# Five-layer recurrent tanh stack: layer 4's weights prepared later, high passes of both halves ahead of the low ones

## The diff under test

Layer 4's row guards and row scale factors are computed on VectorE ahead of the first split, and GpSimd scales layer 4's rows ahead of the factors of the tanh. Its transposes, its high part and its low part move to a later stage, and with them the columns shared by all rows and the second chunk's `x`. In layers 2 to 4 every product does the high passes of both output halves and then the low passes of both (`LOW_LAST = TOTAL`, so in every wave). In the first wave of a chunk `t_hi` is computed from the unshifted target in one operation, and the shift of the target in place comes behind it. The small bias product moves into the first product of layer 0.

```diff
-            row_guards(4)
+            scale_rows(4)
             pool.wait_ge(row_pow_done, 2)
...
             layer_factors(LEAST)
-            scale_rows(4)
...
                     if c == 0 and k == 0:
+                        product_bias()
                         transpose_matrix(1)
...
-                for o in range(HB):
+                def high_passes(o):
...
+                def low_passes(o):
                     if o == 0:
                         pe.wait_ge(split_done[l - 1], splits_until(l - 1, m))
...
+                for o in range(HB):
+                    high_passes(o)
+                    if n >= LOW_LAST:
+                        low_passes(o)
+                if n < LOW_LAST:
+                    for o in range(HB):
+                        low_passes(o)
...
                         first_product()
-                        transpose_matrix(4)
...
                     if (s, l) == (1, 2):
+                        transpose_matrix(4)
+                    elif (s, l) == (1, 3):
                         shared_columns(1)
                         pe.wait_ge(u_done, HB)
                         transpose_x(1)
-                    elif (s, l) == (1, 3):
+                    elif (s, l) == (2, 2):
                         shared_columns(2)
...
                         high_part(1)
-                        weight_high(4)
                         act.wait_ge(back_done, 2)
...
                     elif s == 2 and l == 1:
+                        weight_high(4)
+                        high_part(2)
+                        act.wait_ge(back_done, BACKS)
+                    elif s == 2 and l == 2:
+                        tanh_columns(1)
+                    elif s == 2 and l == 3:
+                        tanh_columns(2)
                         act.wait_ge(xT_mm, 2)
                         x_high()
-                        tanh_columns(1)
-                        act.wait_ge(back_done, BACKS)
-                    elif s == 2 and l == 3:
-                        tanh_columns(2)
...
             row_maxima(4)
+            row_guards(4)
+            row_ups(4)
...
                     dve.wait_ge(tanh_done[1], o + 1)
+                    nc.vector.tensor_scalar(t_hi[1][:, 0, o, :], t, h_col[:, 0, o:o + 1], T_UP[0], ALU.add,
+                                            ALU.mult).then_inc(first_hi, 1)
+                row_powers(2, 4)
+                for o in range(HB):
+                    dve.wait_ge(first_hi, o + 1)
+                    t = tgt[1][:, 0, o, :]
                     nc.vector.tensor_scalar(t, t, h_col[:, 0, o:o + 1], None, ALU.add).then_inc(first_add, 1)
                     dve.wait_ge(first_add, o + 1)
-                    nc.vector.tensor_scalar(t_hi[1][:, 0, o, :], t, T_UP[0], None, ALU.mult).then_inc(first_hi, 1)
-                for o in range(HB):
-                    dve.wait_ge(first_hi, o + 1)
...
                         split_first()
-                        row_ups(4)
-                        row_powers(2, 4)
                         weight_low(3)
...
                     elif (s, l) == (2, 3):
-                        x_low(1)
                         column_input(2)
                         column_step(2)
+                        x_low(1)
...
-                    if (s, l) == (1, 1):
+                    if (s, l) == (1, 2):
                         weight_low(4)
```

More of the change, by code:

```diff
@@ L28, in leaky_tanh_stack @@
     HI_ON_DVE = 1
+    LOW_LAST = TOTAL
     HEAD_AT = LAST - 1
@@ L364, in transpose_x, with product_bias @@
                 last.then_inc(xT_mm, 1)
+            def product_bias():
+                pe.wait_ge(bias_ready, 1)
+                for o in range(HB):
+                    for k in range(HB):
+                        last = nc.tensor.matmul(ps[:, BIAS_BANK, A_BIAS_AT + o:A_BIAS_AT + o + 1],
+                                                w_full[:, k, o * P:(o + 1) * P], bias[:, 0, k:k + 1],
+                                                start=(k == 0), stop=(k == HB - 1))
+                last.then_inc(a_mm, 1)
             def product_t0(c):
@@ L409, in _ @@
                     transpose_x(0)
-            pe.wait_ge(bias_ready, 1)
-            for o in range(HB):
[L412 to L416, removed]
             product_t0(0)
@@ L637, in _ @@
                         keep_u(c)
-                    if l == 2 and s > HI_ON_DVE and 0 < i < WAVES1 and s < TOTAL:
+                    if l == 2 and s > HI_ON_DVE + 1 and 0 < i < WAVES1 and s < TOTAL:
                         high_part(s)
@@ L808, in split @@
                         dve.wait_ge(tanh_done[l], HB * m + o + 1)
+                        last = nc.vector.tensor_scalar(t_hi[l][:, parity, o, :], t[:, o, :], h_col[:, l - 1, o:o + 1],
+                                                       T_UP[0], ALU.add, ALU.mult)
+                    last.then_inc(hi_part[l], 1)
+                    dve.wait_ge(hi_part[l], splits_until(l, m))
+                    for o in range(HB):
                         last = nc.vector.tensor_scalar(t[:, o, :], t[:, o, :], h_col[:, l - 1, o:o + 1], None, ALU.add)
@@ L811, in split @@
                     dve.wait_ge(first_done, (n // WAVES) * (LAST - 1) + l - 1)
-                if high_here:
+                if high_here and w > 0:
                     nc.vector.tensor_scalar(t_hi[l][:, parity], t, T_UP[w], None, ALU.mult).then_inc(hi_part[l], 1)
@@ L900, in _ @@
                         last_sum(c)
-                    if (s, l) == (1, 1):
+                    if (s, l) == (1, 2):
                         weight_low(4)
-                    elif (s, l) == (1, 2):
+                    elif (s, l) == (2, 1):
                         column_input(1)
```

## What the kernel has to compute

```
x_emb = x @ W_in.T + b_in
Wsc = Ws * scales[:, None, None]
h = zeros(L, 2048, H)
repeat 30 times:
    pre = concatenate([x_emb[None], h[:-1]])
    tgt = tanh(einsum('lbi,loi->lbo', pre, Wsc) + bs[:, None, :])
    h = 0.5 * h + 0.5 * tgt
y = h[-1] @ W_head.T + b_head
```

## Where the time went without the edit

| | before |
|---|---|
| time, median of 3 (lowest, highest) | 858.89 us (858.81, 859.00) |
| profiled execution's own time | 858.79 us |
| span of the profiled execution | 857.0 us |
| mean granted TensorE clock | 0.995 |
| TensorE busy | 843.2 us (98%) |
| ScalarE busy | 722.6 us (84%) |
| VectorE busy | 675.8 us (79%) |
| GpSimd busy | 9.7 us (1%) |
| chain of waits, TensorE's share | 97% |

### One profiled run, no edit

How to read it: one execution, slowest core, us unless ns; L and a number is a source line. 1 busy time by engine, 2 the same in 40 slices (tenths; PEclk the granted TensorE clock), 3 DMA queues, 4 the chain that set the end, 5 groups by cost and what they waited for, 6 DMA issues and landing times.

```text
span 857.0 us, 11071 instructions
## 1 busy us (share of the span) xinstructions
PE 843.2 (98%) x4047; PEld 394.7 (46%) x4047; DVE 675.8 (79%) x754; ACT 722.6 (84%) x996; POOL 9.7 (1%) x29
## 2 busy tenths in 40 slices
PE   8899999999999999999999999999999999999996
PEld 6444444444444444444444444444444444444443
DVE  6698778777897877777888878778798878778876
ACT  4589989898888989989798898989878898898984
POOL 2100000000000000000000000000000000000000
PEclk9999999999999999999999999999999999999998
DMA  4000000000000000000000000000000000000000
GB/s 133 26 1 0 1 2 1 1 0 1 1 1 13 1 0 1 1 1 25 1 1 1 13 2 1 0 1 1 1 1 0 11 3 1 1 1 0 1 1 13
DMA packets 6365, 5.63 MB, mean 7 GB/s; under 512 B 412, under 2 KB 6312, under 8 KB 6312
## 3 DMA queue, kind: packets, MB, share of 16 engines
q1 hardware_dynamic: 6144, 4.92, 1.8%
q10 hardware_dynamic: 168, 0.01, 0.0%
HBM read 3.88 MB, written 1.05 MB: 6 GB/s over the span
## 4 chain that ended last, share of the span: by engine, by line
PE 97%; DVE 1%; issue 1%; ACT 1%; POOL 0%; POOLq 0%; DVEq 0%; ACTq 0%
PE ps L223 32%; PE ps L230 31%; PE ps L225 31%; PE ps L477 1%; PE ps L362 0%; PE ps L396 0%; ACT tgt L593 0%; POOL wn_rows L284 0%; PE ps L405 0%; PE ps L336 0%; DVE g L852 0%; ACT t L530 0%; DVE t_lo L815 0%; DVE g L841 0%; DVE t_lo L685 0%
## 5 line engine op out<-in xcount | busy, mean ns | idle before, releaser
L593 ACT ACTIVATE tgt<-ps,bias,back 128x512 f32<-128x512 f32 x616 | 462.0, 776 | 98.0 <-PE ps L230 96.4
L815 DVE SCALAR_TENSOR_TENSOR t_lo<-tgt,t_hi 128x1024 f16<-128x1024 f32 x307 | 376.1, 1225 | 155.6 <-ACT t_hi L611 148.2
L223 PE MATMUL ps<-t_hi,w_hi 128*128 128x512 f16 x1248 | 473.8, 380 | 2.7 <-ACT tgt L593 1.4
L225 PE MATMUL ps<-t_hi,w_lo 128*128 128x512 f16 x1248 | 473.7, 380 | 0.0
L230 PE MATMUL ps<-t_lo,w_hi 128*128 128x512 f16 x1248 | 371.0, 379 | 0.3 <-DVE t_lo L815 0.3
L223 PEld LDWEIGHTS ps<-t_hi,w_hi 128*128 128x128 f16 x1248 | 122.3, 98 | 150.3 <-issue 4.0
L230 PEld LDWEIGHTS ps<-t_lo,w_hi 128*128 128x128 f16 x1248 | 122.1, 98 | 148.4 <-DVE t_lo L815 0.8
L225 PEld LDWEIGHTS ps<-t_hi,w_lo 128*128 128x128 f16 x1248 | 122.2, 98 | 146.0 <-issue 0.8
L813 DVE TENSOR_SCALAR t_hi<-tgt 128x1024 f16<-128x1024 f32 x211 | 144.8, 686 | 2.0 <-ACT tgt L593 1.7
L593 ACT ACTIVATE tgt<-u_sb,bias 128x512 f32<-128x512 f32 x184 | 121.7, 711 | 0.0
L841 DVE SCALAR_TENSOR_TENSOR g<-tgt,g 128x1024 f32<-128x1024 f32 x99 | 120.6, 1218 | 0.6 <-ACT tgt L593 0.6
(11 more groups left out here) (91 smaller groups left out, 153.0 us busy)
## 6 DMA issues: line engine op xcount, KB each, us to landing
x_rows<-in_r_x_dram SPq DMA_DIRECT2D x4, 512.0 KB, 3.6
w_rows<-in_L_rec_Ws_dram SPq DMA_DIRECT2D x5, 256.0 KB, 5.6
out_dram<-y_sb SPq DMA_DIRECT2D x4, 256.0 KB, 2.2
w_in_rows<-in_L_rec_W_in_dram SPq DMA_DIRECT2D x1, 256.0 KB, 4.3
head_rows<-in_L_rec_W_head_dram SPq DMA_DIRECT2D x1, 128.0 KB, 5.5
b_head_all<-in_L_rec_b_head_dram SPq DMA_DIRECT2D x1, 64.0 KB, 5.2
w_scale<-in_L_rec_scales_dram ACTq DMA_DIRECT2D x1, 2.5 KB, 3.4
bias_rows<-in_L_rec_b_in_dram ACTq DMA_DIRECT2D x1, 1.0 KB
```

Of the source, the lines that this page charges most:

```text
L223: nc.tensor.matmul(out, weights_hi[:, k, cols], moving_hi[:, k, :], start=(start and k == 0), stop=False, skip_group_check=True)
L225: nc.tensor.matmul(out, weights_lo[:, k, cols], moving_hi[:, k, :], start=False, stop=False, skip_group_check=True)
L593: nc.scalar.activation(tgt[l][:, parity, o, :], source, ACT.Tanh, bias=bias[:, 1 + l, o:o + 1], scale=scale).then_inc(tanh_done[l], 1)
L815: nc.vector.scalar_tensor_tensor(out=t_lo[l][:, parity], in0=t, scalar=T_UP[w], in1=t_hi[l][:, parity], op0=ALU.mult, op1=ALU.subtract).th ...
```

## A guess before measuring

The prediction took TensorE to bound the kernel from about 45 us on. An opening gain of 5.05 us, less 0.8 us for a tanh wait and 0.85 us in the tail, gave -3.4 us: 855.5 us, range 853.7 to 857.4.

## Timing with the edit

About level: a run takes 0.33% less time than it did.

| | before | after |
|---|---|---|
| time, median of 20 (lowest, highest) | 859.62 us (858.68, 861.47) | 856.66 us (856.25, 858.77) |
| ratio, 95% interval | | 0.9967 (0.9959 to 0.9975), about 2.8 us faster |
| span of the profiled execution | 857.0 us | 854.6 us |
| TensorE busy | 843.2 us (98%) | 841.8 us (99%) |
| ScalarE busy | 722.6 us (84%) | 714.5 us (84%) |

The account below looks back on a forecast made before the run.

Parts of the forecast that it names:

- The clock: Opening, behind the gaps: 11 matmuls took 3.95 us instead of 2.33; with the gaps mostly closed the clock stays up, gaining 1.62 us.
- the opening's gain: Opening: TensorE's idle gaps of 1.98 and 1.45 us and 1.62 us of slow passes go, 5.05 us before 0.8 comes back.
- a tanh half: Opening: the wait for one tanh half (0.78 us) stays, as the next product accumulates into its bank; some 0.8 us back.
- the earlier start in VectorE's queue and the later bias product: Opening: the earlier start in VectorE's queue and the later bias product were claimed to about cancel.
- The tail: Last target: its first half starts behind four high passes of the second half, delaying VectorE's chain; a loss of 0.85 us.
- The rival of a late ScalarE: Later products: ScalarE 0.36 us late at each of 36 accumulator rescales, 13 us in all, ending at 868.5 us; slower 0.05.
- The order in the middle: Middle, TensorE always busy: the new order costs and saves nothing by itself; twelve passes stay twelve.

## Review

### Why the prediction was right, and which term was too small

**The main cause.** The kernel got faster because preparing layer 4's weights left the chain that leads to layer 2's first target. Before, TensorE waited 1.98 us for GpSimd's scaled rows and 1.45 us for the target behind them, and ran the next passes at a granted clock near one half. With layer 4's preparation alone put back, the changed kernel had both gaps again (1.98 and 1.45 us) and took 860.33 us in its lowest run, where the changed kernel took 856.25: 4.1 us, more than the whole gain. With only the order of passes put back it took 854.64, 4.0 us below the kernel before (858.68). Whether GpSimd's earlier scaling or the later transposes would do it alone was not tried.

**The clock.** The forecast took 1.62 us for slow passes that would speed up with the gaps closed: 11 matmuls in 3.95 us, where 11 x 0.212 = 2.33 us would do. This held. With the gaps of the kernel before filled by 14 matmuls that nobody reads, the stretch behind them ran at 1.00 and was 1.63 us shorter, though the chain through GpSimd and ScalarE kept its times. The two levels, 1.00 and 0.50 in the windows, are 2.4 GHz and 1.2 GHz: passes start 0.2155 us apart at the one and 0.42 to 0.43 us apart at the other. The Trainium skill, "TensorE: Matmul & The Clock Gate", section "Wait — 56ns, not 53.3ns?", gives 215.7 and 426.7 ns for back-to-back matmuls of 512 columns; the traces agree with both.

**What was expected to be left of the opening's gain.** The forecast put 0.8 us back for a tanh half that the next product must wait for, so 4.25 us net. The opening won 4.32 us: 4.77 us from layer 1's first product to layer 4's, less 0.45 us ahead of layer 1. (Layer 4's first product starts only 3.93 us earlier, because the execution traced after the change began 0.39 us later.) That the sizes agree is partly luck. The wait for the tanh half is 0.59 us in the trace. Two more, of 0.23 and 0.73 us, were missed: the low part of the first split is finished later, since VectorE now shifts the target behind the early high part. Against them two later waits of the kernel before, 0.33 us for a high part and 0.32 us for a low part, went away, and these were not in the forecast either. Where it let the earlier start in VectorE's queue and the later bias product cancel, it was right: a wait of 0.41 us ahead of layer 2's first product went away, and the 0.45 us ahead of layer 1, where the bias product now stands among the first products, came in.

**The tail: the term that was mis-sized.** The forecast had 0.85 us, four passes that the last target's first half waits longer. This part was right: the first head matmul follows the last product by 2.52 us where it had been 1.69, 0.83 us more. But it stopped there, and the same delay acts once more ahead of the last product. At the very end two layer-4 products follow each other directly; the second accumulates into the bank that the first one's tanh reads, and that tanh now starts later. TensorE waits 0.53 us there. The earlier of the two products ends at 840.65 + 4 x 0.2155 = 841.51 us and the later at 844.79, 3.28 us apart, where twelve passes without a wait take 2.59. Together the tail lost 0.69 + 0.83 = 1.52 us between the traces. With the old order in the last two waves alone the changed kernel was 1.8 us faster (854.43 against 856.25); between the traces it is 1.89 us from layer 1's first product to the end, of which 0.37 us are the clock of the last head matmuls and 1.52 us the order. So the sum should have read -4.32 + 1.52 = -2.8 us, which is also what the ratio of the times gives, where -3.4 was forecast. The spans of the two traces differ by 2.4 us, since the later beginning of the one hides 0.39 us.

**The rival of a late ScalarE.** The forecast named as its strongest rival that ScalarE, getting both halves close together, would come late into later products, over and over, for some 13 us. It did not: TensorE was busy in all 440 us between 400 and 840 us with the new order alone. By the order of the program two other layers' products lie there between a tanh and the product that needs its bank. The wait shows once, where those products run out; there it is the 0.53 us above.

**The order in the middle and in the opening.** In the middle it neither gains nor costs: between 400 and 840 us TensorE is busy throughout with either order. In the opening it wins 0.45 us beside the rest of the change: with the old order put back, layer 4's first product comes 25.17 us after layer 1's, where it comes after 24.72, because a low pass waits in front of the second half. In the lowest runs this is at the edge of what can be seen: the changed kernel with the old order everywhere (854.64) and with it in the last two waves alone (854.43) is 0.2 us apart. The earlier high part of the first split, the later bias product and the moves of the shared columns and of the second chunk's rows netted to about zero: the changed kernel with layer 4's preparation put back (860.33) equals the old kernel with the new order (860.38). None of these moves was tried alone.

### What to carry to other kernels

In a kernel whose main engine is saturated in the middle, look for gain in the first and the last few microseconds, and price a gap at what it idles plus what the engine runs slow behind it: here 3.43 us of idling cost another 1.63 us. A reordering that is free in the steady stream must be followed through the last iterations, where the other work that hid its delay has run out; apply it everywhere but there (here, the old order in the last two waves alone saved 1.52 us by the traces). When a chain waits on a preparation, ask first whether the waiting step needs it: layer 2's target never needed layer 4's weights, it only stood behind them in ScalarE's queue.

### What the runs showed of the hardware

Doing useless work made a kernel faster: 14 added matmuls, in two gaps where TensorE had stood idle for 1.98 and 1.45 us, kept the granted clock at 1.00 and took 2.0 us off the lowest run. What such gaps cost is not fixed: behind the same two gaps 8 passes ran at half the clock in the kernel before, and 13 in one execution of the changed kernel with layer 4's preparation put back.

The clock of the last head matmuls differs between kernels whose waits in front of them are alike. These windows of the kernel before (columns as in the windows above) are the two batches of twelve matmuls.

```profile
849.70:850.40 0.70, 0.68 (x12) 0.67 (x12) 0.67 (x2) 0.00 (x0) 0.00 (x0) 1.00 0.00 0
851.50:852.80 1.30, 1.29 (x12) 1.19 (x12) 0.00 (x0) 0.00 (x0) 0.00 (x0) 0.50 0.00 0
```

After a wait of 1.53 us the first batch ran at full clock, and after another of 0.94 us the second ran at half. With the opening's gaps filled, the same two waits (1.52 and 0.94 us) left both batches at full clock, which is worth 0.6 us; with the change but the old order of passes the clock fell within the second batch. A difference of a few tenths of a microsecond in such a tail is therefore no evidence on the change under test. What decides it stays open.

GpSimd's two scalings of layer 4's rows took 2.12 us while VectorE was making a low part of 1024 elements, 1.46 us in the changed kernel's place, and those of other layers 1.10 us. The Trainium skill, "SBUF — State Buffer", section "Who interferes with whom", says that a VectorE instruction with two SBUF inputs contends with a GpSimd instruction that reads SBUF; the low part has two such inputs (`tgt` and `t_hi`), and the longer scaling fits that. About 1.0 us of the 1.98 us gap would then come from it, an estimate from 2.12 and 1.10 us. No run took the low part away.
